# Weights loaded behind x, second-layer products ordered by width, and statistics in batches of 4 and 12 positions

**Profiler page.** One profiled execution on the slowest core, in us unless ns is written; L12 is line 12 of the kernel. 1 busy time (PEld: TensorE's weight loads), 2 busy tenths in 40 slices (PEclk: granted clock), 3 DMA queues, 4 the chain that ended last, 5 costly groups with the idle time before them and its releaser, 6 DMA issues.

```text
span 205.9 us, 3970 instructions; the slowest of 8 cores (202.1 to 205.9 us)
## 1 busy us (share of the span) xinstructions
PE 156.0 (76%) x1585; PEld 117.9 (57%) x1585; DVE 143.6 (70%) x312; ACT 120.0 (58%) x203; POOL 57.6 (28%) x84
## 2 busy tenths in 40 slices
PE   0079596405999989999997999998699999994000
PEld 0067295305999989998995667653355545452000
DVE  5958993200466764598778989899599987714993
ACT  2009792300347787997597689888798777312300
POOL 8801890029960000000307696000000000000850
PEclk9999557855799999999999999999699999999555
DMA  6867325589199999980000000000000000000356
GB/s 187 220 126 136 97 78 122 156 149 183 36 211 200 187 214 224 211 182 6 3 2 2 3 0 0 3 2 0 0 0 3 0 0 3 2 0 0 111 160 189
DMA packets 16489, 17.54 MB, mean 85 GB/s; under 512 B 2361, under 2 KB 14777, under 8 KB 16470
## 3 DMA queue, kind: packets, MB, share of 16 engines
q1 hardware_dynamic: 15126, 17.24, 36.0%
q10 hardware_dynamic: 1344, 0.04, 0.5%
HBM read 14.58 MB, written 2.70 MB: 84 GB/s over the span
## 4 chain that ended last, share of the span: by engine, by line
PE 51%; DMA 15%; DVE 11%; SPq 10%; ACT 8%; issue 2%; DVEq 1%; POOL 0%; POOLq 0%
PE psum L1067 12%; PE psum L910 11%; PE psum L1033 11%; DMA area<-kz_d 10%; PE psum L1071 6%; SPq L261 5%; SPq L267 4%; PE psum L927 3%; ACT XT L487 3%; DMA kz_d<-KQ 3%; DVE xn_words L860 2%; DMA kraw<-cw 2%; DVE XT L857 2%; DVE am L750 2%; PE psum L947 2%
## 5 line engine op out<-in xcount | busy, mean ns | idle before, releaser
L910 PE MATMUL psum<-XT,area 128*128 128x96 f16 x672 | 42.6, 224 | 12.7 <-DMA area<-kz_d 11.4
L910 PEld LDWEIGHTS psum<-XT,area 128*128 128x128 f16 x672 | 41.2, 143 | 13.2 <-DMA area<-kz_d 11.6
L630 DVE TENSOR_TENSOR XT<-psum,XT 64x384 f16<-64x384 f32 x24 | 13.4, 558 | 32.0 <-ACT XT L408 31.7
L359 POOL TENSOR_TENSOR xn_words<-area,XT 64x512 f32<-64x512 f32 x3 | 7.4, 2495 | 64.2 <-ACT area L535 64.2
L408 ACT ACTIVATE XT<-psum 64x384 f16<-64x384 f32 x24 | 11.9, 498 | 22.4 <-PE psum L898 22.1
L478 ACT ACTIVATE area<-psum,b1s 128x768 f32<-128x768 f32 x24 | 21.6, 901 | 4.9 <-PE psum L1033 4.0
L750 DVE TENSOR_REDUCE am<-area 128x1 f32<-128x1536 f32 (+2 forms) x14 | 20.8, 1512 | 1.2 <-ACT area L478 1.2
L515 ACT ACTIVATE area<-area,gm 128x768 f32<-128x768 f32 x24 | 20.4, 927 | 1.4 <-DVE gm L797 1.4
L351 POOL TENSOR_SCALAR xn_words<-X,VR,SM 96x192 f32<-96x192 f32 x26 | 15.4, 694 | 10.3 <-DVE SM L728 10.3
L870 PE MATMUL psum<-identf,area 128*96 128x128 f32 x32 | 8.1, 395 | 11.6 <-DMA area<-x 11.6
L416 ACT ACTIVATE CO<-psum 128x384 f32<-128x384 f32 x24 | 11.7, 497 | 8.1 <-PE psum L910 7.8
(11 more groups left out here) (155 smaller groups left out, 335.4 us busy)
## 6 DMA issues: line engine op xcount, KB each, us to landing
area<-kz_d SPq DMA_DIRECT2D x48, 224.0 KB, 5.7
area<-x SPq DMA_DIRECT2D x3, 512.0 KB, 6.2
out<-XT SPq DMA_DIRECT2D x2, 512.0 KB, 2.9
area<-x SPq DMA_DIRECT2D x3, 256.0 KB, 9.7
out<-xn_words SPq DMA_DIRECT2D x3, 256.0 KB, 2.9
area<-w SPq DMA_DIRECT2D x5, 114.8 KB
area<-w SPq DMA_DIRECT2D x5, 114.0 KB
out<-XT SPq DMA_DIRECT2D x1, 384.0 KB, 2.5
```

What stands on the lines that cost most here:

```text
L630: v.tensor_tensor(out=halves(k, pair, 1), in0=turned4(pair), in1=halves(k, pair, 0), op=ALU.subtract) \
L910: last = t.matmul(o, BAND[k % SLOTS][:, 2 * g + pair, :, a], XT[:, k * UG + g, pair, :, a:a + H], start=(a == 0), stop=(a == KS - 1))
```

**Starting point.**

- time, median of 3: 208.48 us
- the profiled execution: time, span of its slowest core: 207.74 us, 205.9 us
- busy: PE, DVE, ACT, POOL: 156.0, 143.6, 120.0, 57.6 us
- mean granted TensorE clock of the cores: 0.881 to 0.925
- first convolution unit begins, second begins: 33.4 us, 48.9 us
- first matmul of the first product with W1: 113.3 us
- 28 convolution matmuls at 48.9 us, 42 of them at 54.5 us: 2.45 us, 2.23 us
- 52 matmuls of 128 columns at 26 us (to keep PE busy): 5.00 us
- last matmul of the second product ends: 186.9 us

**Computes.**

```python
# x: (16, 192, 32, 32)
x = x + dwconv7x7(ln_c(x), w_sym)          # w_sym: mean of the four rotations of the 7x7 weights
t = to_tokens(x)                           # (16, 1024, 192)
h = bitlinear(ln_t(t), W1, b1)             # 192 -> 768
h = gelu(h)
t = t + bitlinear(h, W2, b2)               # 768 -> 192
x = from_tokens(t)

def bitlinear(x, W, b):
    # W: in 5 groups of output rows, sign(W - mean of the group)
    y = einsum('btc,oc->bto', x, Wb) + b
    # y: in 5 groups of 3 images, y * 128 / (max|y| + eps), clipped; the 16th image gives 0
```

**Patch.** The weights are loaded in 4 transfers right behind x, and no longer in 10 behind the bands of unit 0; the rows are split at a multiple of 16. The table `kz_d` is stored from ScalarE's queue. The sums and signs of the weights come one convolution unit later. The second statistics' batches hold 4 and 12 positions of each half of the width (`BATCH`), not 8 and 8; `taken(u)` tells each chunk which batch it waits for. In `second`, every unit but the first does all of its lower part and then all of its upper part. Behind the last `spread`, 100 matmuls are added that write to bank 6, which nothing reads after them.

```diff
+WLOADS = 4
...
-BATCH = ((0, 8), (8, 16))
+BATCH = ((0, 4), (4, 16))
...
-SIGNS = {3: (0, 2), 4: (2, 4), 5: (4, 6), 6: (6, 8), 7: (8, 10)}
+SIGNS = {4: (0, 2), 5: (2, 4), 6: (4, 6), 7: (6, 8), 8: (8, 10)}
+SUMS = 4
...
-            sp.wait_ge(ker_step, 9)
-            sp.dma_start(kz_d.rearrange("(p s) n -> p (s n)", s=2), KQ[:, :, :, :, :].rearrange("p s t l a -> p (s t l a)")) \
-                .then_inc(st_ker, 16)
+            f1 = w1[0:GROUPS * 3 * RP1, :].rearrange("(g p r) c -> p g (r c)", g=GROUPS, r=3)
+            f2 = w2[0:GROUPS * RP2, :].rearrange("(g p) f -> p g f", g=GROUPS)
+            for rows_of in (slice(0, RP1 // 16 * 16), slice(RP1 // 16 * 16, RP1)):
+                sp.dma_start(w1w[rows_of], f1[rows_of]).then_inc(ld_w, 16)
+            for rows_of in (slice(0, RP2 // 16 * 16), slice(RP2 // 16 * 16, RP2)):
+                sp.dma_start(w2w[rows_of], f2[rows_of]).then_inc(ld_w, 16)
             sp.wait_ge(st_ker, 16)
...
-                if k == 0:
-                    for q in range(GROUPS):
-                        sp.dma_start(w1w[0:RP1, q, :], w1[q * 3 * RP1:(q + 1) * 3 * RP1, :]
-                                     .rearrange("(p r) c -> p (r c)", r=3)).then_inc(ld_w, 16)
-                    for q in range(GROUPS):
-                        sp.dma_start(w2w[0:RP2, q, :], w2[q * RP2:(q + 1) * RP2, :]).then_inc(ld_w, 16)
...
-            pool.wait_ge(ld_w, 32 * GROUPS)
+            pool.wait_ge(ld_w, 16 * WLOADS)
...
+            act.wait_ge(ker_step, 9)
+            act.dma_start(kz_d.rearrange("(p s) n -> p (s n)", s=2), KQ[:, :, :, :, :].rearrange("p s t l a -> p (s t l a)")) \
+                .then_inc(st_ker, 16)
...
-                if k == 3:
+                if k == SUMS:
                     weight_sums()
-                if k == 4:
+                if k == SUMS + 1:
                     weight_means()
...
-                if u >= 2:
-                    pe.wait_ge(ev2b, u - 1)
-                for n, (w, src) in enumerate(WHOLE):
-                    upper_part(w, src, first=n == 0)
+                if not u:
+                    for n, (w, src) in enumerate(WHOLE):
+                        upper_part(w, src, first=n == 0)
                 for i in range(SPLIT // 2):
                     pe.wait_ge(lo2, 2 * u + i + 1)
                     for n, (w, src) in enumerate(pair(i)):
                         last_a = lower_part(w, src, last=i == SPLIT // 2 - 1 and n == 3)
-                    if i == 0:
-                        for w, src in pair(0):
-                            upper_part(w, src)
                 last_a.then_inc(mm2a, 1)
-                for n, (w, src) in enumerate(pair(1)):
-                    last_b = upper_part(w, src, last=n == 3)
+                if u >= 2:
+                    pe.wait_ge(ev2b, u - 1)
+                rest = ([] if not u else WHOLE) + pair(0) + pair(1)
+                for n, (w, src) in enumerate(rest):
+                    last_b = upper_part(w, src, first=bool(u) and n == 0, last=n == len(rest) - 1)
                 last_b.then_inc(mm2b, 1)
...
             spread(1, gmx2)
+            flat = TT[:, :, :, :].rearrange("p i l n -> p (i l n)")
+            tail = bank[6]
+            pe.wait_ge(gtr, 2)
+            for _ in range(10):
+                t.matmul(tail[:, 0:P], flat[:, 0:P], flat[:, P:2 * P], start=True, stop=True)
+            for _ in range(10):
+                t.matmul(tail[:, 0:P], flat[:, 0:P * 32:32], flat[:, P:2 * P], start=True, stop=True)
+            for _ in range(10):
+                t.matmul(tail[:, 0:P], flat[:, 0:P], flat[:, 0:P * 32:32], start=True, stop=True)
...
+            for _ in range(10):
+                t.matmul(tail[:, 0:2 * P], flat[:, 0:P], flat[:, 0:P * 14:7], start=True, stop=True)
```

More of the change, by code:

```diff
@@ L1098, in _ @@
             spread(1, gmx2)
+            flat = TT[:, :, :, :].rearrange("p i l n -> p (i l n)")
[8 more added lines that the diff above has]
+            for _ in range(10):
+                t.matmul(tail[:, 0:P], flat[:, 0:P], flat[:, 0:P * 7:7], start=True, stop=True)
+            for _ in range(10):
+                t.matmul(tail[:, 0:BH], flat[:, 0:P], flat[:, P:P + BH], start=True, stop=True)
+            for _ in range(10):
+                t.matmul(tail[:, 0:BH], flat[:, 0:P * 7:7], flat[:, P:P + BH], start=True, stop=True)
+            for _ in range(10):
+                t.matmul(tail[:, 0:BH], flat[:, 0:P * 32:32], flat[:, P:P + BH], start=True, stop=True)
+            for _ in range(10):
+                t.matmul(tail[0:BH, 0:P], flat[:, 0:BH], flat[:, P:2 * P], start=True, stop=True)
+            for _ in range(10):
+                t.matmul(tail[0:BH, 0:2 * P], flat[:, 0:BH], flat[:, P:3 * P], start=True, stop=True)
+            for _ in range(10):
+                t.matmul(tail[:, 0:2 * P], flat[:, 0:P], flat[:, 0:P * 14:7], start=True, stop=True)
 def kernel(x, L0_conv_weight, L0_ffn_W1, L0_ffn_b1, L0_ffn_W2, L0_ffn_b2):
```

**Outcome.** Change in run time: +0.95%.

The change makes the kernel slower: the ratio to the kernel before is 1.0095 (95% interval 1.006 to 1.013), about 210.5 us where 208.5 stood. The plain medians of 20 runs each are 212.26 and 208.63 us; they lie further apart because the ratio counts fast runs alone and so leaves out ten of the changed kernel, those over 212.25 us. The runs of the changed kernel spread from 209.11 to 215.19 us, those of the kernel before from 206.80 to 209.72. Their length is not the clock's doing: the slowest core had a granted clock of 0.90 to 0.95 in the ten longest and 0.89 to 0.94 in the other ten. Experiment 3 bears on it. The profiled execution took 209.11 us with a span of 207.2 us on core 1, which was also the core profiled before (207.74 and 205.9 us).

A forecast was written before the change was run, and what follows sets the result against it. Three stages were taken to decide: convolution (band wait), first product (chunk 2's statistics and GpSimd), second product (weight-load holes). 208.5 - 11 + 6.5 - 3 = 201.0 us; predicted 200.8, range 196.8 to 205.0.

The forecast's parts named there:

- The band wait goes: Convolution, second unit: nearly the whole 10.78 us wait for a band queued behind ten weight loads disappears.
- the slow matmuls after the wait: Convolution: 28 matmuls that ran slowly after the band wait speed up, about 0.7 us gained.
- A gain of 11 us at the end of the convolution stage: Convolution: band wait and slow matmuls after it go, later units keep their pace; gain about 11 us.
- x and the table unchanged: Loads before the convolution: weights go behind x, kernel store to another queue; no time given for either being later.
- Loss of 6.5 us in the first product: First product: chunk 2 waits for larger batch 1; stall about 6.2 us, low clock about 1.5, 1.2 perhaps regained.
- 1.2 won back: End of first product: VectorE, which lags there, may regain 1.2 us of the loss.
- Gain of 3 us in the second product: Second product: two width changes left of six, about 0.4 us less in seven units, 0.2 in the first.
- No cost of the 100 last matmuls: Kernel end: matmuls without consumer, 0.1 to 0.2 us each, end before the stores, 16 us later.
- the forecast's strongest way to a slower kernel: Last matmuls outlive stores by 8 us or more, first product stalls 8 us: about 210 us; slower given 0.05.

The follow-up runs named there:

- Experiment 3: Changed kernel, but weight loads issued only when the convolution's table is in memory (its store done): 208.94 us, ratio 1.0006 to the kernel before.

**Why the prediction was wrong.**

The forecast was 200.8 us and faster (0.92); the kernel came out slower, at a ratio of 1.0095. The main cause is in the convolution stage: the weights, loaded early, removed the band wait of 10.8 us, but their sums on GpSimd then ran at the same time as VectorE's last five columns of the first normalisation, which went from 2.42 to 7.12 us and hold up the first band matmul; one of these columns took 3.34 us beside a sum of 3.22 us. With the sums held back until the five columns were done and nothing else changed, the kernel took 204.76 us, ratio 0.9815: that one collision is worth 5.8 us, more than the whole of the measured slowdown. Point by point:

- **The band wait goes (right).** The forecast took the 10.78 us ahead of the second unit as the cost of weights queued between the bands. After the change no such wait is left, and from the first band matmul to the end of the stage it takes 56.7 us where it took 68.4: the 11 us came. (The forecast put the slow matmuls after the wait at 0.7 us; its own numbers, 2.45 and 1.49, give 1.0.) No run separates the new place of the loads from their split at multiples of 16 rows. Between 21 and 31 us the old loads kept the 16 DMA engines 22.1% busy, at 84 GB/s in all. The Trainium skill, in "DMA: Bandwidth & Descriptors", section "Why a DMA increments its semaphore by 16 and not by 1", says that a transfer uses the largest number of engines up to 16 that divides its slowest dimension; by that rule an estimate is 3 engines for 51 rows and 2 for 38. The low busy share of the trace is in keeping with it; the engines were not counted singly here.
- **A gain of 11 us at the end of the convolution stage (wrong, the step that failed).** The forecast assumed that the stage starts where it did and that only the wait inside it changes. The start moved instead: the first band matmul came at 42.2 us, not 33.4. Of the 8.8 us, 4.7 are the five columns, about 2.9 are x, and the rest is smaller work between. The end of the stage gained 3.0 us (evictions from 98.83 us, not 101.80). The forecast asked when the weights would be in and never who was waiting for them: GpSimd did, and it began at once, at 33.6 us instead of 44.9. What the change puts one unit later are VectorE's sums and ScalarE's signs; GpSimd's sums ahead of them wait for nothing but the loads.
- **x and the table unchanged (wrong, terms put at nothing).** The forecast had no term for a later x or a later table, as the weights stand behind x in the queue and the table's store has another queue. On the slowest core x came 2.9 us later, and the table's store took 15.8 us where it had taken 5.2. The late table held nothing up, as TensorE waited for no band on that core. With the weight loads put behind the store the latest core had x at 15.7 us and the time fell by 1.9 us (ratio 1.0006). That the loads behind x do this is shown; how the DMA engines divide themselves between the transfers is not.
- **Loss of 6.5 us in the first product (right mechanism, slightly under).** The forecast said that the smaller first batch gains nothing and that chunk 2 waits for the larger second one: 6.2 us of standing still, 1.5 at the low clock, 1.2 won back. Measured: +7.6 us. TensorE stood still for 5.35 us and then ran 4.2 us at a granted clock of 0.50, its matmuls 0.32 us apart and not 0.16, which is about 2.1 us (an estimate from these figures). The 1.2 us that VectorE was to win back at the end of the stage did not come: the last three `largest` took 3.48 us in both. With the batches alone put back to 8 and 8 the blocks of the first product took 29.4 us again, not 36.8, and the kernel 205.2 us.
- **Gain of 3 us in the second product (right).** A unit went from 4.74 to 4.29 us, and the stage from 41.3 to 38.3 us.
- **No cost of the 100 last matmuls (right, with a smaller margin).** Without them the ratio was 1.0088, with them 1.0095. They ran from 189.95 to 203.4 us and so ended 3.8 us before the span did; the forecast had them done before the stores, the first of which was issued at 191.9 us. The groups with a strided moving operand were the long ones, but they did not outlive the stores, which was the forecast's strongest way to a slower kernel.
- **One cost not foreseen.** The signs that moved to the ninth convolution unit stand before ScalarE's next eviction in the same unit as a weight copy: on the chain of work, from the step to ScalarE ahead of the first weight copies of that unit to the band matmuls behind the second ones, it took 11.3 us (79.87 to 91.21), against 10.3 (83.90 to 94.18). No experiment undid this alone, so the 1.1 us is a reading of two traces.
- **The last line.** The terms add to 201.0 us; the forecast of 200.8 has no term for the other 0.2.

With all three undone (GpSimd's sums later, batches of 8 and 8, weights loaded behind the store of the table) the kernel took 195.16 us. Its convolution stage ended 9.7 us earlier than before the change on the slowest core (92.1 us against 101.8). So the forecast gain of the loads was real, and it was taken back by the collision, by the batches and by the late x.

**What to carry to other kernels.**

When a load is made to land earlier, look up who waits for it and what that engine will then run beside: work that was pushed out of the way by a late load comes back onto a stretch that others need. If it has slack, hold it back with a wait on the end of the critical stretch, as the one-line wait here did for 5.8 us. And on several cores judge a moved transfer by the latest core, not by the middle of them: four of the cores had x by 14.8 us in the changed kernel, where three had it before, while the latest went from 15.5 to 18.1.

**What the runs showed of the hardware that was not expected.**

- A normalised column (VectorE, 96x192 f32 from SBUF to SBUF, one tensor input) took 0.40 us with the sums held back (2.00 us for five, GpSimd's tensor_scalar columns beside the first of them), 0.48 us before the change (2.42 us for five, with such columns beside most of them), and up to 3.34 us beside GpSimd's two-input sum of 51x1440, which took 3.22 us. Against the sum the column cost the length of the other engine's instruction, not a share of it.
- Among the last matmuls, the layout of the moving operand counted and that of the weights hardly did. Timeline of the changed kernel, each row ten matmuls:

```profile
189.95 0.73 PE L1106 MATMUL psum<-TT 128*128 128x128 f16 x10
190.52 0.78 PE L1108 MATMUL psum<-TT 128*128 128x128 f16 x10
191.14 2.33 PE L1110 MATMUL psum<-TT 128*128 128x128 f16 x10
193.29 2.18 PE L1112 MATMUL psum<-TT 128*128 128x128 f16 x10
195.29 0.98 PE L1114 MATMUL psum<-TT 128*128 128x96 f16 x10
```

From start to start, ten with both operands contiguous took 0.57 us, ten with weights at a step of 32 elements 0.62, ten with the moving operand at a step of 32 took 2.15, and ten at a step of 7 took 2.00. The granted clock was 1.00 in the first three of these groups and 0.72 in the fourth.
